# fp16 split products for the attention scores of a linear-attention layer, with a new order of work on ScalarE, GpSimd and VectorE

## The diff under test

- The scores become three fp16 products per head and block (high by high, high by low, low by high), from k_hi, k_lo and the new tiles q_hi, q_lo: 48 matmuls a chunk.
- ScalarE makes q_hi of each chunk. q_lo of chunks 0 and 1 is made by VectorE, of chunks 2 and 3 by GpSimd.
- ScalarE drains the values of chunk 3 before it normalises any tile of the next x; the normalising goes in between the later drains and roundings.
- VectorE takes all four x low parts of the next group, in chunks 2 and 3; GpSimd had two of them. The statistics and quantising steps are moved in VectorE's queue.

```diff
@@ -118,6 +118,7 @@
         k_tok = sb("k_tok", [P, TILES, E], F32)
         k_hi, k_lo = sb("k_hi", [P, KC, GROUP], F16), sb("k_lo", [P, KC, GROUP], F16)
         kt_hi, kt_lo = sb("kt_hi", [P, TILES, E], F16), sb("kt_lo", [P, TILES, E], F16)
+        q_hi, q_lo = sb("q_hi", [P, 2, KC, CHUNK], F16), sb("q_lo", [P, 2, KC, CHUNK], F16)
         a_sb = sb("a_sb", [P, KC, HPB * CHUNK], F32)
         s_diag = sb("s_diag", [P, 2, KC * PAIR], F32)
         z_cum = sb("z_cum", [P, KC, GROUP], F32)
@@ -214,6 +215,8 @@
         khi_ready = [sem(f"khi_ready{m}") for m in range(KC)]
         klo_ready = [sem(f"klo_ready{m}") for m in range(KC)]
         k_turned = sem("k_turned")
+        qhi_ready = sem("qhi_ready")
+        qlo_early, qlo_late = sem("qlo_early"), sem("qlo_late")
         ktok_ready = sem("ktok_ready")
         kv_full = sem("kv_full")
         s_ready = sem("s_ready")
@@ -447,9 +450,11 @@
                     pool.tensor_tensor(y_lo[:, j % 2, :], y_sb[:, 0, :], y_hi[:, j % 2, :],
                                        ALU.subtract).then_inc(ylo_ready, 1)
 
-                def next_low(t):
-                    pool.wait_ge(xn_ready, TILES * (i + 1) + t + 1)
-                    pool.tensor_tensor(xl[:, t, :], xn[:, t, :], xh[:, t, :], ALU.subtract).then_inc(xlo_ready[t], 1)
+                def query_low(j):
+                    pool.wait_ge(qhi_ready, TILES * i + j + 1)
+                    wait(pool, a_full, TILES * i + j - 1)
+                    pool.tensor_tensor(q_lo[:, j % 2, :, :], phi_q[:, :, cols(j)], q_hi[:, j % 2, :, :],
+                                      ALU.subtract).then_inc(qlo_late, 1)
 
                 key_low(0)
                 key_low(1)
@@ -461,21 +466,19 @@
                 keys_by_token(0)
                 for t in range(TILES):
                     last_butterfly(i, t)
+                keys_by_token(1)
                 if not last:
                     layer_norm_rstd(i + 1)
-                keys_by_token(1)
                 keys_by_token(2)
+                query_low(2)
                 y_low(0)
                 scale_ffn(0)
                 keys_by_token(3)
                 y_low(1)
-                if not last:
-                    next_low(2)
+                query_low(3)
                 scale_ffn(1)
                 add_residual(i, 0)
                 y_low(2)
-                if not last:
-                    next_low(3)
                 scale_ffn(2)
                 add_residual(i, 1)
                 y_low(3)
@@ -596,6 +599,12 @@
                     wait(act, qt_ready[(j + 2) % TILES], 16 * (i + j // 2))
                     act.activation(q16[:, j % 2, :], u_round[:, j, :], ACT.Copy, bias=-ROUND).then_inc(q_cast[j], 1)
 
+                def query_high(j):
+                    if j == 0:
+                        act.wait_ge(q_ready, KC * (i + 1))
+                    wait(act, a_full, TILES * i + j - 1)
+                    act.activation(q_hi[:, j % 2, :, :], phi_q[:, :, cols(j)], ACT.Copy).then_inc(qhi_ready, 1)
+
                 def next_x(t):
                     if not last:
                         layer_norm_apply(i + 1, t, xhi_ready[t])
@@ -606,26 +615,30 @@
                 act.wait_ge(den_full, i + 1)
                 wait(act, inv_stored, 16 * i)
                 act.activation(den[:], ps_y[1][:, 0:DEN_COLS], ACT.Identity, bias=eps_scaled[:, 0:1]).then_inc(den_ready, 1)
+                query_high(0)
                 values(1)
                 hadamard_odd(2)
                 hadamard_odd(3)
+                query_high(1)
                 move_residual()
 
                 round_off(0)
                 values(2)
-                next_x(0)
+                query_high(2)
                 round_off(1)
-                next_x(1)
 
                 y_high(0)
                 values(3)
+                query_high(3)
+                next_x(0)
+                drain_ffn(i, 0)
+                next_x(1)
+                round_off(2)
                 next_x(2)
-                drain_ffn(i, 0)
-                round_off(2)
-                next_x(3)
 
                 y_high(1)
                 drain_ffn(i, 1)
+                next_x(3)
                 round_off(3)
 
                 y_high(2)
@@ -779,19 +792,24 @@
                     dve.wait_ge(u_small, 3 * at + 2)
                     dve.reciprocal(u_inv[:, t:t + 1], u_max[:, t:t + 1]).then_inc(u_small, 1)
 
+                def query_low(j):
+                    dve.wait_ge(qhi_ready, TILES * i + j + 1)
+                    wait(dve, a_full, TILES * i + j - 1)
+                    dve.tensor_tensor(q_lo[:, j % 2, :, :], phi_q[:, :, cols(j)], q_hi[:, j % 2, :, :],
+                                      ALU.subtract).then_inc(qlo_early, 1)
+
                 butterfly(0)
                 butterfly(1)
                 if not last:
                     layer_norm_stats(i + 1, TILES - 1)
                 dve.wait_ge(den_ready, i + 1)
                 dve.reciprocal(den[:], den[:]).then_inc(inv_ready, 1)
-                quantise(0)
+                query_low(0)
                 butterfly(2)
                 if not last:
                     dve.wait_ge(ln_stats, 10 * (i + 1) + TILES)
                 butterfly(3)
-                if not last:
-                    layer_norm_variance(i + 1)
+                quantise(0)
                 if first:
                     dve.wait_ge(ternt_done, KC)
                     dve.memset(ps_kv, 0.0).then_inc(kv_clear, 1)
@@ -828,26 +846,31 @@
                         low_part(i + 1, t, xlo_ready[t])
 
                 mask_scores(0)
+                query_low(1)
+                if not last:
+                    layer_norm_variance(i + 1)
                 add_state(0)
                 quantise(1)
-                quantise(2)
                 divide(0)
 
                 mask_scores(1)
                 add_state(1)
+                quantise(2)
                 quantise(3)
-                next_low(0)
-                next_low(1)
                 divide(1)
 
                 mask_scores(2)
                 add_projections(i, 0)
                 add_state(2)
+                next_low(0)
+                next_low(1)
                 divide(2)
 
                 mask_scores(3)
                 add_projections(i, 1)
                 add_state(3)
+                next_low(2)
+                next_low(3)
                 divide(3)
                 add_projections(i, 2)
 
@@ -1001,14 +1024,18 @@
                     if j == 0:
                         pe.wait_ge(u_pairs, 2 * (TILES * i + 2))
                         pe.wait_ge(v_ready, TILES * i + 2)
-                        pe.wait_ge(q_ready, KC * (i + 1))
+                        for m in range(KC):
+                            pe.wait_ge(klo_ready[m], TILES * (i + 1))
                     else:
                         pe.wait_ge(a_ready, 2 * (TILES * i + j))
+                    pe.wait_ge(qlo_early if j < 2 else qlo_late, 2 * i + j % 2 + 1)
                     for m in range(KC):
-                        for h in range(HPB):
-                            rows = slice(h * HEAD_DIM, (h + 1) * HEAD_DIM)
-                            mm = pe.matmul(ps_r[:, h, m * CHUNK:(m + 1) * CHUNK], phi_k[rows, m, cols(j)],
-                                           phi_q[rows, m, cols(j)], start=True, stop=True, skip_group_check=True)
+                        for at, (k_part, q_part) in enumerate(((k_hi, q_hi), (k_hi, q_lo), (k_lo, q_hi))):
+                            for h in range(HPB):
+                                rows = slice(h * HEAD_DIM, (h + 1) * HEAD_DIM)
+                                mm = pe.matmul(ps_r[:, h, m * CHUNK:(m + 1) * CHUNK], k_part[rows, m, cols(j)],
+                                               q_part[rows, j % 2, m, :], start=(at == 0), stop=(at == 2),
+                                               skip_group_check=True)
                     mm.then_inc(a_full, 1)
 
                 def carried_values(j):
```

## The computation

```python
xn = layernorm(x)
# attention, 16 heads of 32, chunks of 128 tokens
phi_q = elu(xn @ Wq.T) + 1;  phi_k = elu(xn @ Wk.T) + 1;  v = xn @ Wv.T
A   = tril(phi_q @ phi_k.T)                  # the scores, per chunk and head
num = A @ v + phi_q @ S_prev                 # S_prev: sum of phi_k^T v of earlier chunks
den = A.sum(-1) + phi_q @ Z_prev + 1e-6      # Z_prev: sum of phi_k of earlier chunks
attn = (num / den) @ Wp.T + bp
# feed-forward: Hadamard turn, 4-bit rounding per token, ternary weights
ffn = quantise4(xn @ H) @ ternary(W_ffn).T
out = x + attn + ffn
```

## The kernel as it stood

| engine | busy us | share of the span |
|---|---|---|
| TensorE (PE) | 1973.5 | 98% |
| VectorE (DVE) | 1631.5 | 81% |
| GpSimd (POOL) | 1342.2 | 67% |
| ScalarE (ACT) | 1194.0 | 59% |

### Its profile

How to read it: one execution, slowest core, us unless ns; L and a number is a source line. 1 busy time by engine, 2 the same in 40 slices (tenths; PEclk the granted TensorE clock), 3 DMA queues, 4 the chain that set the end, 5 groups by cost and what they waited for, 6 DMA issues and landing times.

```text
span 2011.0 us, 61249 instructions
## 1 busy us (share of the span) xinstructions
PE 1973.5 (98%) x24146; PEld 1060.1 (53%) x24146; DVE 1631.5 (81%) x2446; ACT 1194.0 (59%) x2007; POOL 1342.2 (67%) x1185
## 2 busy tenths in 40 slices
PE   4999999999999999999999999999999999999999
PEld 3555555555555555555555555555555555555555
DVE  7888778878778878788887788787788787888876
ACT  4655656656556656556555566565566565565554
POOL 4666766666766667666667666667666676666675
PEclk8999999999999999999999999999999999999999
DMA  4443334343334334244333343343443343444333
GB/s 153 88 99 89 94 75 115 100 102 92 80 88 113 97 91 103 60 114 105 97 91 88 81 115 98 100 96 75 93 110 97 88 106 61 115 105 98 91 64 86
DMA packets 399770, 191.63 MB, mean 95 GB/s; under 512 B 355968, under 2 KB 356096, under 8 KB 399744
## 3 DMA queue, kind: packets, MB, share of 16 engines
q1 hardware_dynamic: 399744, 191.27, 39.7%
HBM read 72.68 MB, written 34.60 MB: 53 GB/s over the span
## 4 chain that ended last, share of the span: by engine, by line
PE 93%; DVE 4%; issue 1%; DMA 1%; ACT 1%; POOL 1%; SPq 0%; DVEq 0%; POOLq 0%; ACTq 0%
PE ps_r L894 32%; PE ps_o L894 18%; PE ps_r L960 8%; PE ps_o L960 8%; PE ps_r L1010 7%; PE ps_y L1050 6%; PE ps_o L916 6%; PE ps_y L1020 4%; PE ps_t L1038 2%; PE ps_y L951 2%; DVE z_cum L746 1%; PE ps_y L894 1%; DVE phi_k L737 0%; DMA z_cum<-den_rows 0%; DVE w_abs L674 0%
## 5 line engine op out<-in xcount | busy, mean ns | idle before, releaser
L545 ACT ACTIVATE phi_e<-ps_r,g_neg 128x512 f32<-128x512 f32 x256 | 175.8, 687 | 309.2 <-PE ps_r L894 306.7
L803 DVE TENSOR_TENSOR a_sb<-ps_r,causal 128x1024 f32<-128x1024 f32 x256 | 300.6, 1215 | 25.6 <-PE ps_r L1010 25.6
L436 POOL TENSOR_TENSOR k_tok<-kt_hi,kt_lo 128x512 f32<-128x512 f16 x128 | 147.8, 1165 | 222.0 <-DVE z_cum L757 216.3
L442 POOL TENSOR_TENSOR ffn<-ffn,ws_row 128x512 f32<-128x512 f32 x128 | 169.3, 1322 | 173.7 <-ACT ffn L524 173.7
L746 DVE TENSOR_TENSOR_SCAN z_cum<-phi_k,z_carry 128x512 f32<-128x512 f32 x128 | 271.3, 2120 | 8.1 <-DVE phi_k L737 0.6
L397 POOL TENSOR_TENSOR o_sb<-both,xb 128x512 f32<-128x512 f32 x127 | 203.3, 1601 | 68.8 <-DVE both L659 68.8
L524 ACT ACTIVATE ffn<-ps_o,u_max 128x512 f32<-128x512 f32 x127 | 87.1, 686 | 231.1 <-PE ps_o L916 231.1
L430 POOL TENSOR_TENSOR k_lo<-phi_k,k_hi 128x512 f16<-128x512 f32 x128 | 203.8, 1612 | 27.3 <-ACT k_hi L533 27.3
L447 POOL TENSOR_TENSOR y_lo<-y_sb,y_hi 128x512 f16<-128x512 f32 x128 | 148.4, 1159 | 109.3 <-ACT y_hi L588 109.3
L388 POOL TENSOR_TENSOR u_round<-u_pair 128x256 f32<-128x256 f32 x256 | 178.1, 727 | 33.0 <-DVE u_pair L767 33.0
L547 ACT ACTIVATE phi_z<-ps_r,phi_scale,g_qk 128x512 f32<-128x512 f32 x256 | 197.2, 770 | 0.0
(11 more groups left out here) (201 smaller groups left out, 4561.0 us busy)
## 6 DMA issues: line engine op xcount, KB each, us to landing
x_in<-in_L_attn_x_dram SPq DMA_DIRECT2D x32, 1024.0 KB, 5.4
z_cum<-den_rows SPq DMA_DIRECT2D x128, 256.0 KB, 4.5
out_dram<-o_sb SPq DMA_DIRECT2D x31, 1024.0 KB, 4.6
xt_hi<-xh SPq DMA_TRANSPOSE x128, 2.4
xt_lo<-xl SPq DMA_TRANSPOSE x128, 2.4
kt_hi<-k_hi SPq DMA_TRANSPOSE x128, 3.9
kt_lo<-k_lo SPq DMA_TRANSPOSE x128, 3.0
qt<-q SPq DMA_TRANSPOSE x128, 2.4
```

The costliest lines, as they stand in the source:

```text
L436: pool.tensor_tensor(k_tok[:, j, :], kt_hi[:, j, :], kt_lo[:, j, :], ALU.add).then_inc(ktok_ready, 1)
L442: pool.tensor_tensor(ffn[:, j % 2, :], ffn[:, j % 2, :], ws_row[:], ALU.mult).then_inc(ffn_ready, 1)
L545: act.activation(phi_e[:, m % 2, :], ps_p[m % 2], ACT.Relu, scale=g_neg[:, w:w + 1]).then_inc(parts, 1)
L803: dve.tensor_tensor(a_sb[:, 2 * b:2 * b + 2, :].rearrange("p m (h n) -> p h m n", h=HPB), ps_r[:, :, 2 * b * CHUNK:2 * (b + 1) * CHUNK].re ...
```

## Forecast, written ahead of the run

TensorE, busy for 98% of the span, was taken as the bound. Scores would save 38 us, but the wait in chunk 3 would leave the kernel 0 to 13 us slower; 6 us taken: 2018 us, range 1980 to 2048.

## On the chip

Slower: a run takes 1.4% more time than it did.

The changed kernel takes 2041.57 us (median of four runs, 2040.27 to 2042.04) against 2012.78 us before (also four runs): ratio 1.0142, interval 1.0124 to 1.0159. That is 28.8 us slower, 0.9 us for each of the 32 groups on average.

A forecast was written before the change was run, and what follows sets the result against it.

The forecast's parts named there:

- The new scores would cost 0.8 us a chunk instead of 1.10: TensorE's scores: 48 fp16 instructions at the denominators' pace of about 17 ns each, about 0.8 us a chunk against 1.10.
- The slow rival: TensorE's scores: fp16 weight loads might hold them at the old 34 ns per instruction, 1.6 us a chunk; no separate chance given.
- TensorE would stop ahead of the scores of chunk 3: Scores of chunk 3 wait for GpSimd's last query low part, ending at 1016.3 or later; TensorE otherwise there at about 1015.4.
- this contention: GpSimd's two subtractions of 1.16 us in chunk 3, against VectorE's x low parts: end at 1016.6 or later instead of 1016.3.
- 0.3 us would be saved in each of the four chunks: TensorE's scores: 0.3 us saved a chunk, 1.2 us a group, 38 us over 32 groups, little of it expected to be kept.
- The arrival at chunk 3: When TensorE would reach the scores of chunk 3 without the wait: about 1015.4, against 1016.02 before.
- with ScalarE a microsecond earlier nothing would wait in chunk 3: Strongest faster case: ScalarE's queue runs a microsecond earlier than counted, the whole 38 us come out, 1975 us; no separate chance.
- The sum: Whole kernel: each group ends between level and 0.4 us later, 0 to 13 us in all, 6 us taken.
- the terms of the chain: Chunk 3's query low part: from 1006.7, 6.6 us, 0.5 us for y's high part, two GpSimd subtractions of 1.16 us; end 1016.3.
- the upper end of 0.4 us a group: End of a group with scores of 0.8 us: at most 0.4 us later than before.

## Afterwards

### Why the prediction was right in direction and too small in size

**Main cause.** The fp16 scores do save time, but the new order of work takes more than they save. TensorE stops for 1.55 us a group ahead of the scores of chunk 3, for the query low part that GpSimd makes last in a row behind three tiles of x on ScalarE, and for another 0.37 us ahead of the next group's key products, for transposes that SyncE could only start once the fourth tile of x was normalised, behind the drain of chunk 1. Against 1.05 us saved that is 0.87 us lost a group, near the 0.91 us measured over a group and the 28.8 us of the whole. With the fp16 scores kept and all else in the order of before, the kernel took 2000.2 us, where the kernel before took 2011.1 us in the same series of runs; the changed kernel took 2041.6 us, against 2012.8 us for the one before in its own series. And with just two operations moved in the changed kernel (the query low part ahead of a low part of y, the fourth tile of x ahead of a drain) it took 2001.7 us.

- *The new scores would cost 0.8 us a chunk instead of 1.10.* Right: 0.78 us for 48 instructions, 16 ns each, against 35 ns for each of the 32 instructions of fp32 (1.11 us). The price had been read off the 64 short instructions of the denominators. The slow rival, fp16 instructions at the 34 ns of the old ones and 1.6 us a chunk, did not come about. The Trainium skill, in "FP8 and Floating Point Precision", section "TensorE Precision Notes", says that true FP32 takes four passes through the array; with one pass for each fp16 product an estimate from that page is three quarters of the time, 0.83 us. The trace is a little below it, at 0.78 us.
- *TensorE would stop ahead of the scores of chunk 3, behind a chain from ScalarE's three tiles over y's high and low part to the query low part.* The chain came as described. The stop was estimated at 0.9 to 1.2 us and is 1.55 us. Part of the gap is in the last two links: two GpSimd subtractions were taken at 1.16 us each and took 1.27 and 1.60 us beside VectorE's x low parts, 0.55 us more. The prediction named this contention and allowed 0.3 us for it. VectorE paid as well: 2.26 us for two x low parts that take 1.28 us alone. The Trainium skill, in "SBUF — State Buffer", section "Who interferes with whom", says that a VectorE instruction with two SBUF inputs contends with a GpSimd instruction that reads SBUF; this trace agrees.
- *0.3 us would be saved in each of the four chunks, 1.2 us a group.* Chunks 1 to 3 save 0.33 us each. Chunk 0 keeps only 0.06 us of that, since TensorE reaches the next product early and waits for VectorE's butterfly (a step of the Hadamard turn); 1.05 us are saved in all. The arrival at chunk 3 had been worked out from chunks 1 and 2 alone, so this did not hurt the sum.
- *Nothing but that low part would hold the gain back; with ScalarE a microsecond earlier nothing would wait in chunk 3 and the whole 38 us would come out, 1975 us.* This is the step that failed. SyncE's transposes were left out of the sum. They cost 0.37 us a group beside the first stop, and above all they were a second gate (a thing that TensorE has to wait for) that the first one hid. With the query low part moved ahead, so that the scores of chunk 3 no longer waited, the kernel took 2042.0 us, as much as without the move: the stop ahead of the key products grew from 0.37 to 1.92 us. The 1975 us held no ground either: with the first gate opened in that way the kernel was still slower than before, and with the fourth tile moved up as well it took 2001.7 us. A ScalarE queue that runs a microsecond earlier was not tried.
- *The sum.* 0 to 13 us were forecast and 28.8 us came. A group was to lose 0 to 0.4 us and lost 0.91: some 0.35 to 0.65 us too little for the first stop and 0.37 us for the second, which was not in the sum, less 0.15 us, as 1.05 us were saved where the sum had counted 0.9. Two slips of adding are in it as well: the terms of the chain (1006.7, 6.6, 0.5 and twice 1.16 us) give an arrival at 1016.1 and not at 1016.3, and the upper end of 0.4 us a group comes out as 0.3 from the arrival at 1016.6. The range, up to 2048 us, held the result because it was wide; the centre, 2018 us, did not come from a complete list of waits.

Why did the transposes not bind before? There the fourth tile's high part started at 1010.29, 13.6 us after the scores of chunk 0 (996.69); after the change it starts 18.3 us after them (1030.89 against 1012.58), 4.7 us later. Before, the last transpose left SyncE's queue at 1021.90, 3.5 us ahead of the key products at 1025.39; landing took another 1.2 us, so 2.3 us were to spare (an estimate from the median of 2.4 us from issue to landing). After the change it left at 1040.84 (two issues of 2.53 us in all from 1038.31), 3.1 us later when both are counted from the scores of chunk 0, and landed at 1042.08, and TensorE had been ready at about 1041.8. The slack was used up. Rows of the timelines before:

```profile
1010.29 0.80 ACT L503 ACTIVATE xh<-x_in,shift,rstd 128x512 f16<-128x512 f32 x1
...
1018.43 3.47 SPq L273 DMA_TRANSPOSE xt_lo<-xl  x2
...
1025.39 0.38 PE L894 MATMUL ps_r<-xt_hi,wk_hi 128*128 128x512 f16 x1
```

What pushed the fourth tile can be read from the two traces, though no run tried the parts of the new order one by one. From the start of the drain of chunk 3's values to that tile ScalarE took 3.8 us before (1006.46 to 1010.29) and 9.0 us after (1021.93 to 1030.89). The 5.1 us between them are 0.5 us for the query high part, 2.8 us for two tiles that stood ahead of the drain before, and 1.8 us for the high part of y and the drain of chunk 1, a wait of 0.6 us for TensorE included. So ScalarE's own order did it. VectorE's later statistics and quantising make ScalarE idle for 2.48 us ahead of the rounding of chunk 1 (waits of that kind come to 113 us in all after the change and to 1.3 us before it), but they did not delay the drain: in both kernels it begins within 0.2 us of the end of the product that it drains (1006.28 and 1021.80).

The reordering had a reason that the runs also show: with the old order and fp16 scores, TensorE waits 0.76 us in chunk 1 for the drain of the values of chunk 3. The change removed this wait and bought it with 1.92 us elsewhere. With the two operations moved, the new order comes out no better than the old one, at 2001.7 against 2000.2 us.

### What to carry to other kernels

When the engine that bounds the kernel is made faster, list every queue that must deliver to it before the loop closes, the DMA queue's own included, with its slack; a row of transposes of 1.2 us each is a queue like any other. Two gates that end near each other hide each other: removing the one that the profile names can win nothing until the other is opened too, so test them alone and together. In queues that run in program order, put first the short operation that the bounding engine waits for (a query low part whose input has been there for 8 us), and the long preparatory work of the next round behind it, but no later than its own row of followers can bear.

### What the runs showed of the hardware that was not expected

- Removing a stop of 1.5 us a group from TensorE (46 us in all) changed the time by nothing measurable, 2042.0 against 2041.6 us, since the row of transposes on SyncE ran on its own clock: seven issues of 1.3 us from start to start, and 2.45 us until the last landed.
- The fp16 scores on 32 rows run at 16 ns an instruction, about that of the instructions of the denominators with 32 columns of weights (64 in 1.03 us from start to start), though each loads 128 columns of weights.
